# Four stages of a graph-and-attention kernel: block loads issued in another place and form, decay gates widened by POOL, expert weights broadcast by DMA, router scores on 32-column tiles

## The chip, the cores and the metric

One NeuronCore of a Trainium2 chip runs the whole program in one launch. The metric is the time of one launch on the device in microseconds (us). The engines are named as the profile names them: PE is TensorE (matmul), DVE is VectorE, ACT is ScalarE, POOL is GpSimd, and SP is SyncE, whose queue here issues nearly all DMA transfers. All data are 4-byte floats. The trace has two records for each matmul, so that "x32" in a row of PE is 16 matmuls.

## What is computed

Input `x` is 10000 rows of 512, with 10000 edges (`src`, `dst`). Four residual layers follow one another, each on a layernorm of its input:

```python
x = x + L0_gnn(layernorm(x))   # mean over in-edges, two 512x512 linear maps
x = x + L0_ffn(layernorm(x))   # 2 shared experts, 8 routed ones of width 64, the best 2 of a softmax, gelu
x = x + L1_gnn(layernorm(x))   # sum over 5000 edges, two-layer net with relu
x = x + L1_ffn(layernorm(x))   # 4 memories, 2 per token: gated delta rule over time, 8 heads of 64

def step(S, x):                # the delta rule, per memory and head
    qt, kt, vt, bt, gt = x
    S = S * jnp.exp(gt)[..., None, None]
    delta = (vt[None] - jnp.einsum('bhk,ebhkv->ebhv', kt, S)) * bt[..., None]
    S = S + kt[None, :, :, :, None] * delta[..., None, :]
    return S, jnp.einsum('bhk,ebhkv->ebhv', qt * scale, S)
```

Two routers are involved: the expert gate of `L0_ffn` (8 scores per row) and the logits of `L1_ffn` (20 per row: memory, beta and decay).

## The kernel before, in words

The program is a chain of functions, each a block of five instruction streams (one per engine) that are tied by semaphores; an engine works its stream strictly in order. `node_sums` and `edge_sums` gather and sum over edges, `project` makes keys, queries and values and scatters them into chunks of 128 tokens, `finish` gathers the outputs and applies the last projection. The change leaves these as they are and touches four others.

**`first_layer`** (L668 to L1057, 20 steps) works on 4 x 125 rows per step and overlaps four stages: (a) the node layer (`node`, L845), (c) the expert layer for the group before, (d) transposes of the next. On PE a step is, in order: down projection of the last group (`down`, L839, L840) with the transposes of x1n between its four parts, `node(0)`, the gate scores (`gates`, L850: for each of the four row groups four matmuls with 125 rows of features as weights and 8 columns of the gate matrix streaming), `node(1)` and `node(2)`, the transposes of the finished expert weights `cw` to `cwT` (L887), `node(3)`, and five times `rise` (L857, the up projection of 128 of the 640 hidden rows for 500 tokens). After each `rise` but the first comes a `widen` (L864): one matmul with the constant `spread` that copies two rows of `cwT` (one expert each) to 2 x 64 partitions, into PSUM `wide` or `small`. DVE makes the softmax and the best two from the scores (L1008 to L1028), copies `cwT` out (L1035), and multiplies the hidden rows by the widened weights in four instructions (L1047); `down` of the next step waits for these.

**`second_gnn`** (L1060 to L1320, 20 steps) is PE work throughout. Here the logits of `L1_ffn` are scored too: `logit` (L1184), 16 matmuls of 20 columns per step, eight after `node(0)` and eight after `node(1)`.

**`chunk_products`** (L1650 to L1906, 160 chunks) makes for each chunk of 128 tokens the products of keys with keys and queries (`product`, L1786), times the decay between tokens. The decay is made of the gates: DVE's `prepare` copies the chunk's 8 gates into `gall` (L1865) and widens them to 8 x 64 columns (`gu`, L1866); PE sums them along time (`dsum`, L1804); ACT takes the exponential (`dec`, L1825); DVE cuts the triangle (L1881) and multiplies the products (L1887, L1888). SP loads the chunk (L1694) and stores the result to the scratch buffers `bk` and `aq` (L1698, L1699). The products' 32x32 diagonal blocks of the first 32 chunks come back to POOL (`kg_blocks`, L1729), which inverts them by substitution: `take_off` (L1909) is a multiply (L1915) and a subtraction (L1917), for each of 31 distances m and, here, two heads at a time, as one long block of 248 instructions. The inverses go out to `inv`.

**`recur`** (L1949 to L2336, 160 steps) runs the delta rule chunk by chunk. Each step needs the chunk's inverses `c_tt`, its values `c_X`, the blocks below the diagonal `c_ad` (from `bk`), the chunk itself `c_comp`, and the products `c_qk`, all loaded by SP two chunks ahead into two buffers, and it leaves `c_O` for `orows`. PE uses `c_ad` in `below` (L2149: 16 matmuls of 32x32 tiles), and `c_X` (which POOL completes from `c_comp` at L2100) at L2200. Other matmuls of a step are L2177, L2188, L2210, L2223, L2157 and L2234. POOL inverts the blocks of the next 32 chunks meanwhile. SP's stream for one step is written out by hand, in this order (L2028 to L2048): hold, `load_t`; hold, `load_x`, which is one DMA for `c_X` (L2023) and eight for `c_ad` (L2026); three holds, `load`; hold, two stores of `c_O` (L2043); a wait until the stores of the step before landed (L2046); hold, `load_q` (L2014). In the last four steps of a group of 32, two loads of `kg_blocks` for POOL stand ahead (L2073).

```python
def load_x(c, u):
    sp.dma_start(X[u][:, :, 0:DK], heads(rows[bass.ds(c * CH, CH), V:V + D])).then_inc(x_in[u], 16)
    for e in range(4):
        for s in range(2):
            sp.dma_start(ad[u][32 * e:32 * e + 32, :, s, :], line(bk[bass.ds(c, 1), first[s], 32 * H:64 * H]).rearrange("p (b e i) -> p b e i", b=2, e=4)[:, :, e, :]).then_inc(d_in[u], 16)
```

`hold` is a wait on a semaphore followed by an empty instruction. Names in the profile carry a prefix for the function: `b_` first layer, `d_` second, `f_` products, `c_` recurrence, `kg_` tiles shared by the last two.

## Time and profile before

| | us |
|---|---|
| three timed runs, median (lowest to highest) | 7212.51 (7204.47 to 7217.73) |
| the profiled execution, its time | 7212.37 |
| its span, first to last instruction | 7210.8 |
| PE busy, matmuls | 6378.0 (88% of the span) |
| PE busy, weight loads | 3814.7 (53%) |
| DVE busy | 4018.8 (56%) |
| ACT busy | 2121.4 (29%) |
| POOL busy | 2271.9 (32%) |

The mean granted clock of PE is 0.918 of full speed. Shares of the whole span say little here, since each stage has another limit; the stages lie one after the other, and the views below are of stretches within one stage. A row of a timeline is: start, duration, engine, line of the kernel, operation, output<-inputs, shapes, and how many instructions of one kind it merges; in brackets the idle time ahead of it and what ended it. "SPq" is the DMA queue of SP, whose durations are the time an issue takes on SP, not the transfer.

### The profile page before, as it was taken

The numbers are of one execution on the slowest core, as the hardware profiler recorded it, in microseconds if no ns is written. First come the engines' busy times: TensorE is split into PE (matmuls) and PEld (weight loads), VectorE is DVE, ScalarE is ACT, GpSimd is POOL, SyncE is SP. The second block draws the span as 40 slices with busy tenths as digits, with TensorE's granted clock in tenths as the row PEclk, the third lists the DMA queues.
The fourth block names the chain that finished last, engine by engine and source line by source line (L and its number), as shares of the span: only waits on it lengthen the run. The fifth ranks groups of instructions, "written<-read, shape, count | busy, mean of one in ns | idle before, by whom it ended". The sixth has DMA issues, their size and how long they took to land. (4 is left out here: it accounts for less than half of the span.)

```text
span 7210.8 us, 149593 instructions
## 1 busy us (share of the span) xinstructions
PE 6378.0 (88%) x48274; PEld 3814.7 (53%) x48274; DVE 4018.8 (56%) x10301; ACT 2121.4 (29%) x4078; POOL 2271.9 (32%) x1461
## 2 busy tenths in 40 slices
PE   3998999999966799979999776788888889897999
PEld 1444444444422455534444444577878788785444
DVE  3775444444343445467666677654555555454655
ACT  1332111111111112111111444454544545453222
POOL 2552000000067000012222086075665657112431
PEclk8998999999988899989999999987888878888999
DMA  8875333323158667545554877845555565545664
GB/s 212 178 168 150 104 98 96 99 92 98 34 121 170 156 171 183 152 154 179 177 174 166 262 240 249 268 132 158 140 150 149 142 157 134 150 132 152 187 176 130
DMA packets 848561, 1124.97 MB, mean 156 GB/s; under 512 B 456881, under 2 KB 502841, under 8 KB 845834
## 3 DMA queue, kind: packets, MB, share of 16 engines
q1 hardware_dynamic: 624218, 782.52, 38.7%
q0 software_dynamic: 220576, 318.70, 16.6%
q10 hardware_dynamic: 3600, 22.06, 1.1%
q14 instruction: 128, 1.05, 0.0%
q8 instruction: 39, 0.64, 0.0%
HBM read 615.25 MB, written 506.89 MB: 156 GB/s over the span
## 5 line engine op out<-in xcount | busy, mean ns | idle before, releaser
L1540 PE MATMUL e_proj<-e_w,e_feat 128*125 128x512 f32 x1920 | 828.8, 595 | 32.6 <-DMA e_feat<-h3T 16.6
L1540 PEld LDWEIGHTS e_proj<-e_w,e_feat 128*125 128x125 f32 x1920 | 361.9, 189 | 498.3 <-issue 481.4
L1915 POOL TENSOR_TENSOR kg_tmp<-kg_blocks,kg_inverse 128x480 f32<-128x480 f32 (+30 forms) x248 | 483.5, 1949 | 194.7 <-DMA kg_blocks<-bk 155.4
L1917 POOL TENSOR_TENSOR kg_inverse<-kg_inverse,kg_tmp 128x480 f32<-128x480 f32 (+30 forms) x248 | 513.1, 2069 | 35.3 <-issue 0.6
L2318 DVE SCALAR_TENSOR_TENSOR c_S<-c_S,kg_total,c_sg 128x64 f32<-128x64 f32 x1280 | 273.6, 276 | 404.3 <-PE c_sg L2188 404.1
L2310 DVE TENSOR_TENSOR c_U<-c_uw,c_us 64x512 f32<-64x512 f32 x320 | 219.1, 685 | 399.9 <-PE c_us L2177 399.5
L2100 POOL TENSOR_TENSOR c_X<-c_comp,kg_gamma 128x512 f32<-128x512 f32 x160 | 177.9, 1112 | 831.1 <-DMA c_comp<-rows 811.5
L2200 PE MATMUL c_banks<-c_X,c_td 128*128 128x128 f32 x2560 | 417.8, 330 | 17.7 <-POOLq L2101 15.5
L2177 PE MATMUL c_us<-c_S,c_wq 64*128 64x64 f32 x5120 | 415.5, 308 | 11.5 <-issue 7.1
L1577 POOL DMA_INDIRECT rows<-e_row,e_ix x160 | 223.7, 1398 | 603.2 <-DVEq L1628 382.8
L2200 PEld LDWEIGHTS c_banks<-c_X,c_td 128*128 128x128 f32 x2560 | 384.9, 238 | 33.6 <-issue 20.6
L2177 PEld LDWEIGHTS c_us<-c_S,c_wq 64*128 64x128 f32 x5120 | 369.8, 214 | 55.6 <-issue 44.6
L814 POOL DMA_DIRECT2D table<-k_zero x42 | 31.7, 758 | 1111.3 <-PE b_turned L825 1106.8
L2271 ACT ACTIVATE c_uw<-c_banks 128x512 f32<-128x512 f32 x320 | 191.3, 598 | 595.4 <-PE c_banks L2200 593.5
L839 PE MATMUL b_acc<-bw_wdown,b_hid 128*125 128x512 f32 x800 | 358.9, 595 | 0.0
L857 PE MATMUL b_up<-b_featC,bw_wup 128*128 128x500 f32 x800 | 352.8, 588 | 0.0
L390 PE MATMUL a_acc<-a_w,a_feat 128*125 128x512 f32 x640 | 292.2, 612 | 55.7 <-DVE a_xin L337 55.6
L593 PE MATMUL n_total<-n_gath,n_eq 125*125 125x512 f32 x400 | 214.7, 701 | 128.9 <-DVEq L557 95.9
L845 PE MATMUL b_acc<-bw_w,b_featB 128*125 128x512 f32 x640 | 321.1, 655 | 2.6 <-DVE b_x L983 1.9
L2452 PE MATMUL g_pg<-g_wg,g_feat 128*125 128x512 f32 x640 | 292.1, 600 | 34.1 <-DMA g_feat<-h3T 21.5
L1565 ACT ACTIVATE e_row<-e_proj 125x512 f32<-125x512 f32 x240 | 126.0, 597 | 619.1 <-PE e_proj L1540 564.2
L1193 PE MATMUL d_acc<-dw_w,d_hid 128*125 128x512 f32 x640 | 291.1, 598 | 0.8 <-ACT d_hid L1251 0.8
(370 smaller groups left out, 11932.6 us busy)
## 6 DMA issues: line engine op xcount, KB each, us to landing
f_comp<-rows SPq DMA_DIRECT2D x160, 516.0 KB
c_comp<-rows SPq DMA_DIRECT2D x160, 516.0 KB
table<-k_zero POOLq DMA_DIRECT2D x42, 1024.0 KB, 7.0
bk<-f_pk SPq DMA_DIRECT2D x160, 256.0 KB
aq<-f_pq SPq DMA_DIRECT2D x160, 256.0 KB
c_X<-rows SPq DMA_DIRECT2D x160, 256.0 KB
c_qk<-aq SPq DMA_DIRECT2D x160, 256.0 KB
orows<-c_O SPq DMA_DIRECT2D x320, 128.0 KB, 3.3
```

The lines of the kernel that those rows point to most:

```text
L390: m = pe.matmul(acc[g % 2][0:R, :], feat[:, k, g * R:(g + 1) * R], w1[:, k, :], start=(k == 0), stop=(k == KC - 1))
L839: pe.matmul(acc[g % 2][0:R, :], hid[:, h, g * R:(g + 1) * R], wdown[:, h, :], start=(h == 0), stop=False)
L845: m = pe.matmul(acc[g % 2][0:R, :], featB[:, k, g * R:(g + 1) * R], w2[:, k, :], start=(k == 0), stop=(k == KC - 1))
L857: m = pe.matmul(up[h % 2][:, 0:GR], wup[:, k, h * 128:(h + 1) * 128], featC[:, k, :], start=(k == 0), stop=(k == KC - 1))
L1193: m = pe.matmul(acc[g % 2][0:R, :], hid[:, k, g * R:(g + 1) * R], w2[:, k, :], start=(k == 0), stop=(k == KC - 1))
L1540: m = pe.matmul(proj[g % 2][j][:], feat[u][:, k, g * R:(g + 1) * R], wt[:, j, k, :], start=(k == 0), stop=(k == KC - 1))
L1915: eng.tensor_tensor(t, B[:, 0:m, h0:h1, m:m + 1].to_broadcast(shape), r[:, m:m + 1, h0:h1, m:32].to_broadcast(shape), ALU.mult)
L1917: eng.tensor_tensor(r[:, 0:m, h0:h1, m:32], r[:, 0:m, h0:h1, m:32], t, ALU.subtract)
L2177: mm = pe.matmul(us[:, v, p * DK:(p + 1) * DK], wq[w][halfs[v], p, 2 * s:2 * s + 2, :].rearrange("p a i -> p (a i)"), S[s][halfs[v], p], s ...
L2200: mm = pe.matmul(yb[j][:, h, :], td[u][:, 4 * j + h, :], X[u][:, 4 * j + h, :], start=True, stop=True)
L2318: dve.scalar_tensor_tensor(S[1 - s][:, p, :], S[s][:, p, :], g.total[:, bass.ds(r * 8 + s * 4 + p, 1)], sg[:, s, p, :], ALU.mult, ALU.add) ...
L2452: mm = pe.matmul(pg[g % 2][:], feat[u][:, k, g * R:(g + 1) * R], wg[:, k, :], start=(k == 0), stop=(k == KC - 1))
```

## The change

The diff makes four edits.

1. *First layer.* `widen` and the constant `spread` go. SP stores the eight expert rows of `cwT` to a scratch buffer `shared` in DRAM, waits for it, and loads them back with two broadcast DMAs (64 partitions x 4 x 500 floats each, 512 KB) into `wideS`, which DVE's four multiplies read from SBUF. `gates` is split: `scores` multiplies the features by the gate matrix (padded to 32 columns) in four matmuls of 500 columns, each on its own 32-column strip of the array and its own 32 partitions of PSUM; ACT copies this to `flat`; after `node(0)` four matmuls with the constant `sel` add the four strips. The fourth transpose of x1n moves ahead of the last `down`.
2. *Second layer.* The logits are made in the same way: `scores` after `node(0)`, four adding matmuls after `node(1)`.
3. *Products.* `prepare` goes from DVE. ACT copies the gates into `gall`; POOL widens them into `gu`, which now has four buffers, up to four chunks ahead. POOL's `take_off` is cut into parts of four heads each, one part every second chunk from chunk 40 on, with a widening for each chunk between them.
4. *Recurrence.* `c_ad` is loaded by four DMAs in place of eight, each to all 128 partitions, and its place is right behind `load_t` at the head of the step, behind a hold on `crossfull` (the matmuls that read the buffer before).

```diff
--- first_layer, SP
+                    if c:
+                        sp.wait_ge(cwT_ready, n)
+                        sp.dma_start(shared, cwT[0:ER, :]).then_inc(s_out, 16)
+                        sp.wait_ge(s_out, n * 16)
+                        for e in range(2):
+                            sp.dma_start(wideS[64 * e:64 * e + 64], shared.rearrange("(h e) r -> e h r", e=2)[e].unsqueeze(0).to_broadcast([64, ER // 2, GR])).then_inc(s_in, 16)
--- first_layer, PE
+                    def scores():
+                        hold(pe, K, tfree, t0 + CU + 2)
+                        for k in range(KC):
+                            m = pe.matmul(wide[32 * k:32 * k + 32, 0:GR], wgate[:, k, :], featC[:, k, :], start=True, stop=True, tile_position=(0, 32 * k))
+                        m.then_inc(flatfull, 1)
                     def gates(g):
-                        for k in range(KC):
-                            m = pe.matmul(small[0:R, g * ER:(g + 1) * ER], featC[:, k, g * R:(g + 1) * R], wgate[:, k, :], start=(k == 0), stop=(k == KC - 1))
+                        m = pe.matmul(small[0:R, g * ER:(g + 1) * ER], flat[:, g * R:(g + 1) * R], sel[:], start=True, stop=True)
-                    def widen(h):
-                        pe.wait_ge(wfree, (n - 1) * NR + h + 1)
-                        if h == 0:
-                            pe.wait_ge(cwT_ready, n)
-                        pe.matmul(spreads[h % 2][:, 0:GR], spread[:, h, :], cwT[:], start=True, stop=True).then_inc(wfull, 1)
--- first_layer, DVE
-                            dve.wait_ge(wfull, (n - 1) * NR + h + 1)
+                            if h == 0:
+                                dve.wait_ge(s_in, n * 32)
                             hc = HC - NR + h
-                            dve.tensor_tensor(hid[:, hc, :], spreads[h % 2][:, 0:GR], hid[:, hc, :], ALU.mult).then_inc(wfree, 1)
+                            dve.tensor_tensor(hid[:, hc, :], wideS[:, h, :], hid[:, hc, :], ALU.mult).then_inc(wfree, 1)
...
--- chunk_products, SP
-                        hold(sp, K, dfull, c + 3)
+                        hold(sp, K, dfull, c + JB + 1)
+                        hold(sp, K, kept, c + 1)
                         load(c + JB, j)
--- chunk_products, POOL
-                for h in range(0, H, 2):
-                    for m in range(31, 0, -1):
-                        take_off(pool, g.blocks, g.inverse, g.tmp, h, h + 2, m)
+                def widen(i, j):
+                    c = i * JB + j
+                    hold(pool, K, c_in[j], (i + 1) * 16)
+                    hold(pool, K, dfull, c + 1)
+                    pool.tensor_tensor(gu[j][:], g.steps[:].unsqueeze(1).to_broadcast([128, H, SUB]),
+                                       comp[j][:, DECAY:DECAY + H].unsqueeze(2).to_broadcast([128, H, SUB]), ALU.mult)
+                    pool.drain().then_inc(gu_ready, 1)
...
+                for c in range(JB * (FB + 2), NCH):
+                    widen(c // JB, c % JB)
+                    n = c - JB * (FB + 2)
+                    e = n - 4 * len(parts)
+                    if e < 0 and n % 2 == 0:
...
+                        k = n // 2
+                        h = 4 * (k // len(parts))
+                        for m in parts[k % len(parts)]:
+                            take_off(pool, g.blocks, g.inverse, g.tmp, h, h + 4, m)
--- chunk_products, DVE
-                    dve.tensor_copy(gall[:, bass.ds(c, 1), :].rearrange("p a h -> p (a h)"), comp[j][:, DECAY:DECAY + H])
-                    dve.tensor_tensor(gu[u][:], g.steps[:].unsqueeze(1).to_broadcast([128, H, SUB]),
-                                      comp[j][:, DECAY:DECAY + H].unsqueeze(2).to_broadcast([128, H, SUB]), ALU.mult).then_inc(gu_ready, 1)
--- recur, SP
-                    for e in range(4):
-                        for s in range(2):
-                            sp.dma_start(ad[u][32 * e:32 * e + 32, :, s, :], line(bk[bass.ds(c, 1), first[s], 32 * H:64 * H]).rearrange("p (b e i) -> p b e i", b=2, e=4)[:, :, e, :]).then_inc(d_in[u], 16)
+                def load_d(c, u):
+                    for s in range(2):
+                        for b in range(2):
+                            sp.dma_start(ad[u][:, s, b, :], bk[bass.ds(c, 1), first[s], 32 * H + 128 * b:32 * H + 128 * b + 128].rearrange("a p (e i) -> (a e) p i", e=4)).then_inc(d_in[u], 16)
...
                         load_t(n + 2, u)
+                        hold(sp, K, crossfull, n + 1)
+                        load_d(n + 2, u)
                         hold(sp, K, afull, n * 2 + 2)
                         load_x(n + 2, u)
```

What the edits do to the order of an engine's instructions is read from the two programs. First PE in the loop of `first_layer`, from the last `down` on (`b_acc<-bw_wdown` is `down`, `b_acc<-bw_w` is `node`). Before:

```order
L825 MATMUL b_turned<-k_ident,b_x1n 128x125 x4
L845 MATMUL b_acc<-bw_w,b_featB 125x512 x4
L850 MATMUL b_small<-bw_wgate,b_featC 125x8 x16
L845 MATMUL b_acc<-bw_w,b_featB 125x512 x8
L887 MATMUL b_wide<-k_ident,b_cw 10x125 x4
L845 MATMUL b_acc<-bw_w,b_featB 125x512 x4
L857 MATMUL b_up<-b_featC,bw_wup 128x500 x8
L864 MATMUL b_wide<-b_cwT,b_spread 128x500
L857 MATMUL b_up<-b_featC,bw_wup 128x500 x4
L864 MATMUL b_small<-b_cwT,b_spread 128x500
```

and now:

```order
L834 MATMUL b_turned<-k_ident,b_x1n 128x125 x8
L849 MATMUL b_acc<-bw_wdown,b_hid 125x512 x5
L850 MATMUL b_acc<-bw_bdown,b_cwT 125x512
L861 MATMUL b_wide<-b_featC,bw_wgate 32x500 x4
L855 MATMUL b_acc<-bw_w,b_featB 125x512 x4
L865 MATMUL b_small<-b_sel,b_flat 125x8 x4
L855 MATMUL b_acc<-bw_w,b_featB 125x512 x8
L900 MATMUL b_wide<-k_ident,b_cw 10x125 x4
L855 MATMUL b_acc<-bw_w,b_featB 125x512 x4
L872 MATMUL b_up<-b_featC,bw_wup 128x500 x12
```

The 16 narrow matmuls have become four wide ones ahead of `node(0)` and four narrow ones behind it, and the widening matmuls between the `rise` parts are gone. Second, SP in the steady part of `recur`. Before, and then now:

```order
L2020 DMA c_tt<-inv 128x256
L2023 DMA c_X<-rows 128x8x64
L2026 DMA c_ad<-bk 32x2x32 x8
L2017 DMA c_comp<-rows 128x1032
L2043 DMA orows<-c_O 64x512 x2
L2014 DMA c_qk<-aq 128x512
```

```order
L2054 DMA c_tt<-inv 128x256
L2062 DMA c_ad<-bk 128x1x32 x4
L2057 DMA c_X<-rows 128x8x64
L2051 DMA c_comp<-rows 128x1032
L2081 DMA orows<-c_O 64x512 x2
L2048 DMA c_qk<-aq 128x512
```

The loads of `c_ad` have moved ahead of `c_X` and are four. Third, POOL in the products from chunk 40 on; before, the solve stood here alone:

```order
L1915 TENSOR_TENSOR kg_tmp<-kg_blocks,kg_inverse 128x62
L1917 TENSOR_TENSOR kg_inverse<-kg_inverse,kg_tmp 128x31x2
L1915 TENSOR_TENSOR kg_tmp<-kg_blocks,kg_inverse 128x120
L1917 TENSOR_TENSOR kg_inverse<-kg_inverse,kg_tmp 128x30x2x2
L1915 TENSOR_TENSOR kg_tmp<-kg_blocks,kg_inverse 128x174
L1917 TENSOR_TENSOR kg_inverse<-kg_inverse,kg_tmp 128x29x2x3
```

```order
L1949 TENSOR_TENSOR kg_tmp<-kg_blocks,kg_inverse 128x348
L1951 TENSOR_TENSOR kg_inverse<-kg_inverse,kg_tmp 128x29x4x3
L1789 TENSOR_TENSOR f_gu<-kg_steps,f_comp 128x512 x2
L1949 TENSOR_TENSOR kg_tmp<-kg_blocks,kg_inverse 128x448
L1951 TENSOR_TENSOR kg_inverse<-kg_inverse,kg_tmp 128x28x4x4
L1949 TENSOR_TENSOR kg_tmp<-kg_blocks,kg_inverse 128x540
L1951 TENSOR_TENSOR kg_inverse<-kg_inverse,kg_tmp 128x27x4x5
L1789 TENSOR_TENSOR f_gu<-kg_steps,f_comp 128x512 x2
```

The instructions of the solve are half as many and twice as wide, and after each part come two widenings of the gates, each of which waits for its chunk to be loaded and for PE to have read the buffer.

## Rows read from the trace of the kernel before

**Rows 1.** Windows: us, busy (instructions) of PE PEld DVE ACT POOL; clock, DMA share, GB/s
```profile
900.00:1080.00 180.00, 179.39 (x515) 80.67 (x514) 78.92 (x236) 29.44 (x45) 4.49 (x6) 0.97 0.32 100
...
5220.00:5400.00 180.00, 159.72 (x2741) 143.28 (x2742) 98.44 (x209) 85.90 (x192) 115.84 (x54) 0.81 0.56 149
```

**Rows 2.** Timeline of PE, one step of the first layer
```profile
1237.59 0.59 PE L887 MATMUL b_wide<-k_ident,b_cw 125*10 125x125 f32 x4
...
1248.25 1.10 PE L864 MATMUL b_wide<-b_cwT,b_spread 10*128 10x500 f32 x2
1249.29 3.62 PE L857 MATMUL b_up<-b_featC,bw_wup 128*128 128x500 f32 x8
...
1288.43 3.60 PE L845 MATMUL b_acc<-bw_w,b_featB 128*125 128x512 f32 x8
1291.87 4.16 PE L850 MATMUL b_small<-bw_wgate,b_featC 128*125 128x8 f32 x32
1295.88 2.05 PE L845 MATMUL b_acc<-bw_w,b_featB 128*125 128x512 f32 x2
```

**Rows 3.** Timeline of DVE in the same step
```profile
1231.50 0.18 DVE L1008 TENSOR_TENSOR b_lg<-b_small,bw_gbias 125x32 f32<-125x32 f32 x1
...
1236.48 0.19 DVE L1028 TENSOR_TENSOR b_cw<-b_ta,b_pr 125x32 f32<-125x32 f32 x1
```

**Rows 4.** Timeline of PE, one step of the second layer
```profile
2720.61 1.82 PE L1184 MATMUL d_small<-dw_wl,d_featB 128*125 128x20 f32 x16
2722.27 3.68 PE L1193 MATMUL d_acc<-dw_w,d_hid 128*125 128x512 f32 x8
```

**Rows 5.** Timeline of a quiet stretch of the products
```profile
4563.39 1.10 PE L1786 MATMUL f_kq<-f_bq 64*64 64x128 f32 x32 [0.49 <-DVEq L1890]
4563.62 0.17 DVE L1865 COPY ka_gall<-f_comp 128x8 f32 x1 [0.61 <-issue]
...
4563.70 0.68 DVE L1866 TENSOR_TENSOR f_gu<-kg_steps,f_comp 128x512 f32<-128x512 f32 x1
...
4565.48 0.41 DVE L1888 TENSOR_TENSOR f_pq<-f_kq,f_dec 128x256 f32<-128x256 f32 x1
...
4567.06 0.17 DVE L1865 COPY ka_gall<-f_comp 128x8 f32 x1 [0.50 <-issue]
```

**Rows 6.** Groups of DVE beside the solve, 4180 to 4480 us: busy us, mean ns | idle
```profile
L1881 DVE TENSOR_TENSOR f_dec<-f_dec,kg_steps 128x512 f32<-128x512 f32 x63 | 86.2, 1367 | 0.0
```

**Rows 7.** Groups of POOL by shape, whole span: busy us, mean ns | idle
```profile
L1915 POOL TENSOR_TENSOR kg_tmp<-kg_blocks,kg_inverse 128x1920 f32<-128x1920 f32 x8 | 30.3, 3784 | 1.4 <-issue 1.4
...
L1915 POOL TENSOR_TENSOR kg_tmp<-kg_blocks,kg_inverse 128x480 f32<-128x480 f32 x16 | 20.0, 1253 | 2.3
```

**Rows 8.** Timeline of SP's queue in the recurrence
```profile
5200.73 0.35 SPq L2014 DMA_DIRECT2D c_qk<-aq  x1
...
5203.08 3.95 SPq L2026 DMA_DIRECT2D c_ad<-bk  x8
...
5212.16 0.36 SPq L2014 DMA_DIRECT2D c_qk<-aq  x1
```

**Rows 9.** Waits of SP's queue, 5000 to 6000 us: us, times, longest
```profile
SPq L2046 <- DMA orows<-c_O: 229.9, 84, 4.8
```

**Rows 10.** Timeline of SP's queue where blocks for POOL are loaded
```profile
5420.64 1.35 SPq L2073 DMA_DIRECT2D kg_blocks<-bk  x2
```

**Rows 11.** Waits, 4640 to 6560 us: us, times, longest
```profile
PE c_banks L2149 <- DMA c_ad<-bk: 124.4, 73, 6.8
```

**Rows 12.** Timeline of PE, two steps of the recurrence
```profile
5407.78 1.97 PE L2177 MATMUL c_us<-c_S,c_wq 64*128 64x64 f32 x16
...
5415.29 1.11 PE L2177 MATMUL c_us<-c_S,c_wq 64*128 64x64 f32 x16
```

**Rows 13.** DMA queue, 5205 to 5208 us: packets, MB, share of 16 engines
```profile
q1 hardware_dynamic: 507, 0.05, 12.2%
```

**Rows 14.** DMA queue on the page, whole span
```profile
q1 hardware_dynamic: 624218, 782.52, 38.7%
```

More of the change, by code:

```diff
@@ L665, in early_second, with gather_rows, first_layer @@
     return E
-def first_layer(nc, K, E, y, table, w, x2, h2, tables1):
+def gather_rows(dve, K, sel, n):
+    dve.tensor_copy(sel[:], K.ident[:, 0:n])
+    for k in range(1, KC):
+        dve.drain()
+        dve.tensor_tensor(sel[:], sel[:], K.ident[:, 32 * k:32 * k + n], ALU.add)
+    dve.drain()
+def first_layer(nc, K, E, y, table, w, x2, h2, tables1, shared):
     with ExitStack() as ctx:
@@ L715, in first_layer @@
         h2rows = h2.rearrange("(n r) d -> r n d", r=R)
-        spreads = (wide, small)
         NB = NG // 2
@@ L1177, in rise, with scores @@
                         m.then_inc(hfull, 1)
+                    def scores():
+                        hold(pe, K, tfree, t0 + KC + 2)
+                        for k in range(KC):
+                            m = pe.matmul(wide[32 * k:32 * k + 32, 0:GR], wl[:, k, :], featB[1 - u][:, k, :], start=True, stop=True, tile_position=(0, 32 * k))
+                        m.then_inc(flatfull, 1)
                     def logit(g):
                         if g == 0:
-                            pe.wait_ge(tfree, t0 + KC + 2)
+                            pe.wait_ge(flat_ready, n)
                             pe.wait_ge(lfree, n)
-                        for k in range(KC):
-                            m = pe.matmul(small[0:R, g * NL:(g + 1) * NL], featB[1 - u][:, k, g * R:(g + 1) * R], wl[:, k, :], start=(k == 0), stop=(k == KC - 1))
+                        m = pe.matmul(small[0:R, g * NL:(g + 1) * NL], flat[:, g * R:(g + 1) * R], sel[:], start=True, stop=True)
                         if g == G - 1:
@@ L1211, in step @@
                     if b:
-                        logit(0)
-                        logit(1)
+                        scores()
                     if a:
@@ L1216, in step @@
                     if b:
-                        logit(2)
-                        logit(3)
+                        for g in range(G):
+                            logit(g)
                     if more:
@@ L1662, in chunk_products @@
         bq = [P.sb(f"bq{u}", [128, 4, 2, 128]) for u in range(2)]
-        gu = [P.sb(f"gu{u}", [128, H, SUB]) for u in range(2)]
+        gu = [P.sb(f"gu{j}", [128, H, SUB]) for j in range(JB)]
         dec = [P.sb(f"dec{j}", [128, H, SUB]) for j in range(JB)]
@@ L1678, in chunk_products @@
         FB = CG // JB
+        parts = shares(1150, 4)
         spans = [(0, 64), (64, 128), (128, NCH)]
@@ L1803, in step @@
                         pe.wait_ge(dec_ready, c + 1)
-                        pe.matmul(dsum[u][:], g.later[:], gu[u][:].rearrange("p h i -> p (h i)"), start=True, stop=True).then_inc(dfull, 1)
+                        pe.matmul(dsum[u][:], g.later[:], gu[j][:].rearrange("p h i -> p (h i)"), start=True, stop=True).then_inc(dfull, 1)
                 steps(pe, step)
@@ L1891, in step @@
                         dve.nop().then_inc(dec_free, 1)
-                prepare(0, 0, 0)
                 for j in range(JB):
-                    step(0, j, j >= 1, True)
-                with dve.Fori(0, NB - 2) as i:
+                    step(0, j, j >= 1)
+                with dve.Fori(0, NB - 1) as i:
                     for j in range(JB):
-                        step(i + 1, j, True, True)
-                for j in range(JB):
-                    step(NB - 1, j, True, j < JB - 1)
-                step(NB, 0, True, False)
+                        step(i + 1, j, True)
+                step(NB, 0, True)
                 dve.wait_ge(gated, len(spans))
@@ L2055, in _ @@
                 for u in range(2):
+                    load_d(u, u)
                     load_x(u, u)
```

100 lines of the change are left out of this document (54 added, 46 removed).

## The prediction, made before the changed kernel ran

> **What bounds the kernel now.** The profiled execution took 7212.37 us (span 7210.8 us) and the three timed runs have a median of 7212.51 us, so the sum below starts from 7212.4 us. The change touches four of the seven stages, and I read each one for what ends its waits last: first the table of windows, then the timeline of one steady step, then the waits.
>
> In the first layer TensorE is the bound: it is busy without a gap at an almost full clock, and its rows follow one another with no idle time [rows 1, 2]. The second layer is the same [rows 4]. So in both a matmul removed is worth its time, unless VectorE becomes late.
>
> In the products VectorE is the bound. A quiet chunk lasts 3.44 us, from one copy of the gates (L1865) to the next [rows 5]; TensorE waits for VectorE (L1890) in each chunk and then runs its 32 records. While POOL solves blocks, the multiply at L1881 takes 1367 ns, where its twin L1866 beside an idle POOL takes 0.68 us, and a chunk lasts 300 us / 63 = 4.76 us [rows 5, 6].
>
> In the recurrence the bound is SP, which issues the loads. TensorE is busy 160 of 180 us, at a clock of 0.81 [rows 1]. One cycle of SP, from one c_qk issue to the next, lasts 5212.16 - 5200.73 = 11.43 us, and 3.95 us of it are the eight c_ad issues, 0.49 us each [rows 8]. The queue's own waits name nothing but the landing of orows, 229.9 us in 1000 us, 84 times, which is one step per 11.9 us; SP never waits for a compute engine [rows 9]. TensorE waits 124.4 us for c_ad, in 73 places [rows 11], and the gaps pull its clock down: the same 16 records of L2177 take 1.97 us at the lower of the two levels (1.2 GHz) and 1.11 us at the upper [rows 12].
>
> **First layer.** Removed: the four widening matmuls per step, each 1249.29 - 1248.25 = 1.04 us [rows 2], 4.16 us per step and 20 steps: **-83 us**. The broadcast that replaces them stands on SP behind cwT. The first widening stands at 1248.25 us, 10.7 us after the transposes L887 that feed it [rows 2]; VectorE needs the wide weights only behind that, and the down projection, which reads the product, comes after the last of the four. Two transfers of 512 KB and one short write have that cover; if it is gone, VectorE stalls at its first gating multiply, and the down projection behind it is late by the rest. I cost this at nothing.
>
> The scores: 16 matmuls of 8 columns take 1295.88 - 1291.87 = 4.01 us [rows 2]. In their place stand four of 500 columns on 32-column tiles, and four of 8 columns at 4.01/16 = 0.25 us, 1.0 us. A full-width matmul of 512 columns takes 3.44/4 = 0.86 us (L845, 1288.43 to 1291.87) [rows 2]. No row shows column tiles of 32. The upper end is all four in series, 3.4 us. The nearest row is L1786: 16 matmuls (32 records) of 64x64 tiles, 128 columns each, in 1.10 us [rows 5], where in series at 0.86/4 = 0.215 us they would take 3.4 us. That is 3.1 times as fast with four tiles, so I take 3.44/3.1 = 1.1 us; the lower end is 0.86 us. The saving is 4.0 - 1.1 - 1.0 = 1.9 us, but I count it as nothing: the chain on VectorE from the logits at 1231.50 to the expert weights at 1236.48 us is followed 0.9 us later by the transposes L887, which wait for it [rows 2, 3]. That chain is started by VectorE's layernorm, not by the scores, so TensorE would reach L887 too early; at most 0.9 us x 20 = 18 us are left. The ends for this stage are -101 and -35 us (the latter if the broadcast comes 2.4 us late).
>
> **Second layer.** Two groups of eight logit matmuls, 1.66 us each (2720.61 to 2722.27 us) [rows 4]: 3.3 us per step. In their place 1.1 us of scores and four matmuls at 1.66/8 = 0.21 us, 0.8 us. Here nothing on VectorE stands between: (3.3 - 1.9) x 20 = **-28 us**. With tiles in series it is 3.4 + 0.8 - 3.3 = 0.9 us more, +18 us. The constants made at the start of both stages are under 1 us and hidden by the weight loads.
>
> **Products.** VectorE loses the copy (0.17 us), the widening (0.68 us) and the idle 0.5 to 0.6 us ahead of the copy [rows 5]; the copy on ScalarE is off the path. VectorE keeps 0.68 + 4 x 0.41 us and its gaps, about 2.9 us, and TensorE needs about as much. With POOL beside it for a part of each chunk I take 3.2 us in place of 3.5, for 60 quiet chunks: -18 us. POOL now has a widening per chunk, 512 elements wide: by the 480-element row 1.25 us. The solve is cut into 25 parts for each of two groups of four heads, one part every second chunk, chunks 40 to 139. Its price from the rows by shape: (3784 - 1253) ns / 1440 = 1.76 ns per element and 0.41 us per instruction [rows 7]. One half group has 4 x (sum over m of m(32 - m) = 5456) = 21824 elements, twice (multiply and subtract) for two groups: 87296 x 1.76 ns + 124 x 0.41 us = 205 us, or 2.05 us per chunk. With the widening and its drains and holds, some 0.4 us, POOL's pace is 3.7 us; VectorE with L1881 at 1.37 us comes to 3.7 to 4.0 us. I take 3.9: 68 chunks that took 4.76 us save 58 us, 32 that took 3.5 lose 13 us, and I take 8 us off for the places where the block loads of the solve still delay SP. In all **-55 us**; ends: -10 us (POOL at 4.3 us) and -100 us (VectorE undisturbed).
>
> **Recurrence.** Eight c_ad issues become four, ahead of the load of X, with one hold on crossfull that is met by then. What one issue of the new shape (128 partitions, 128 pieces of 128 B, three levels) costs on SP, no row shows. The lower end is the old issue, 0.49 us [rows 8]: 1.97 us less. The nearest row is the load of kg_blocks, from the same buffer bk into a rearranged tile: 1.35/2 = 0.675 us [rows 10], with no register work between its two issues. In the loop each issue has a register instruction ahead of it, for which I add 0.15 us by estimate: 4 x 0.825 = 3.3 us. So 3.95 - 3.3 = 0.65 us come off SP's cycle: 160 x 0.65 = **-104 us**. The dear end is 1.0 us an issue, at which nothing is won. What is late next is the load of comp, POOL's multiply behind it and the matmuls on X; they move up with the queue by the same 0.65 us, so the step follows SP. TensorE, idle for less, should hold its clock a little longer; the waits for c_ad should fall, since they land ahead of X. What is queued behind the moved loads on SP is X, comp, orows and qk, all earlier by 0.65 us except X, which is later by the 3.3 us and was never waited for.
>
> **Sum.** 83 + 28 + 55 + 104 = 270: 7212.4 - 270 = **6942 us**.
>
> **The rivals.** *The new issues are as cheap as the old ones* (0.49 us). The recurrence then gains 160 x 1.97 = 315 us, and some clock with it; TensorE's full-clock records say that it could follow [rows 12]. Against it speaks kg_blocks. 7212 - 166 - 315 = 6731 us, chance 0.15.
>
> *Column tiles run one after the other.* Then the second layer is 18 us worse than now in place of 28 better, and the first loses about 0.3 us a step: 6942 + 46 + 6 = 6994 us. Rows 5 speak against it, though they have both row and column tiles. Chance 0.08.
>
> *POOL becomes the bound of the products* at 4.5 us or more for a hundred chunks, each part late for the widenings behind it; the look-ahead of four chunks speaks against it. The 55 us are gone: 6997 us, chance 0.08.
>
> *Slower: the blocks land late.* In a stretch of 3 us in which c_ad was being issued, 507 packets took 12.2% of 16 engines, 11.5 ns each [rows 13]; over the whole kernel a packet of this queue took 0.387 x 16 x 7210.8 / 624218 = 71.5 ns [rows 14]. If the 512 pieces of a chunk went to four engines, they would need 1.5 us at the first price, which is hidden, and 9.2 us at the second. Against 3.3 us of issues and about 1.7 us to land, that is 4.2 us later; the earlier place gives back some 1.1 us, and 3.1 us x 160 = 496 us are added: 7212 - 166 + 496 = 7542 us. It decides from 1.0 us of lateness on (166/160), about 55 ns a packet. The low price is the one of these very packets, so I give it 0.05. The Trainium skill, DMA: Bandwidth & Descriptors, section Why a DMA increments its semaphore by 16 and not by 1, says that a transfer goes to the largest number of engines up to 16 that divides the slowest dimension of both sides; the source now has a slowest dimension of 4, which by that rule makes four engines, and no run here shows it.
>
> *The removed work was hidden anyway* in all four stages: then about 7205 us, chance 0.02; the unbroken rows of TensorE speak against it.
>
> **How the numbers follow.** The forecast has 0.62, the rivals 0.15, 0.08, 0.08, 0.05 and 0.02. About 0.2% (14 us) is what a measurement of this kernel can tell from no change. Faster: 0.62 + 0.15 + 0.08 + 0.08 = 0.93, less 0.01 for two of the bad ends together, 0.92; same 0.03; slower 0.05. The range runs from the cheap issues, 6740, to 7090 us, which takes in the dear issue (+104) with one more term lost (+46).
>
> **What would show it.** Right: no widening matmuls and a step of the first layer about 4 us shorter; 32-column scores of four in about 1.1 us; chunks of the products near 3.2 us quiet and 3.9 us beside the solve, VectorE's L1865 and L1866 gone; four c_ad issues in about 3.3 us and an SP cycle near 10.8 us, with orows still its only wait. Wrong: column scores in 3.4 us, a wait of VectorE for the broadcast, TensorE waiting for POOL's widening, c_ad issues at 0.5 or above 1 us each, or c_ad landing after TensorE wants it.

## The result, and the profile after

The changed kernel takes 6993.9 us (median of 4 runs, 6980.91 to 6997.12), against 7213.35 us before (4 runs): a ratio of 0.9695, with a 95% interval of 0.968 to 0.971. The forecast was 6942 us in a range of 6740 to 7090 us. The profiled execution took 6996.85 us, with a span of 6995.2 us and a mean granted clock of 0.933 (0.918 before). So 216 us were gained between the two profiled executions (219 us between the medians) where 270 us were forecast, and the stages show where the others stayed. Each stage is measured in both traces between the first and the last run of one instruction:

| stage, from the first to the last ... | before, us | after, us | change | forecast |
|---|---|---|---|---|
| first layer, copy of cwT (DVE) | 705.72 to 1970.50 | 698.48 to 1864.57 | -98.7 | -83 |
| second layer, write of x3n (DVE) | 2416.51 to 3076.62 | 2304.82 to 2937.36 | -27.6 | -28 |
| products, exponential of dec (ACT) | 3994.78 to 4654.97 | 3863.31 to 4466.16 | -57.3 | -55 |
| recurrence, write of c_O (DVE) | 4721.17 to 6578.78 | 4532.51 to 6363.27 | -26.8 | -104 |

Three terms came out as forecast or better; the recurrence gave a quarter of what it should have. Its SP queue, in the timeline of the changed kernel:

```profile
5007.85 0.34 SPq L2048 DMA_DIRECT2D c_qk<-aq  x1
5008.83 0.33 SPq L2054 DMA_DIRECT2D c_tt<-inv  x1
5009.42 2.92 SPq L2062 DMA_DIRECT2D c_ad<-bk  x4
5012.71 0.39 SPq L2057 DMA_DIRECT2D c_X<-rows  x1
5013.59 0.34 SPq L2051 DMA_DIRECT2D c_comp<-rows  x1
5014.23 1.33 SPq L2081 DMA_DIRECT2D orows<-c_O  x2
5019.25 0.34 SPq L2048 DMA_DIRECT2D c_qk<-aq  x1
```

The four c_ad issues take 2.92 us where the eight took 3.95 us [rows 8], so 1.03 us came off, more than the 0.65 us of the forecast. Yet this cycle, from c_qk to c_qk, is 5019.25 - 5007.85 = 11.40 us, where the one in rows 8 was 11.43 us; over the whole stage a step went from 1857.6/159 = 11.68 to 1830.8/159 = 11.51 us. The queue's own waits over 1000 us of the changed kernel say what took the place (columns: us in total, times, longest):

```profile
SPq L2084 <- DMA orows<-c_O: 292.2, 85, 5.4
```

The wait for the landing of the stores is 292.2/85 = 3.44 us a step, where it was 229.9/84 = 2.74 us [rows 9]. TensorE's waits show the other side: c_ad is late for less time (in as many places), and X, which POOL completes from comp, is late instead (waits of the changed kernel, 4450 to 6345 us, us, times, longest):

```profile
PE c_banks L2239 <- POOLq L2140: 128.7, 100, 5.4
...
PE c_banks L2188 <- DMA c_ad<-bk: 74.6, 73, 4.3
```

Before, the wait for c_ad was 124.4 us in 73 places [rows 11], and that for POOL 15.5 us in 20 places.

In the first layer the rows of TensorE (one step, timeline of the changed kernel) are now:

```profile
1237.14 1.05 PE L861 MATMUL b_wide<-b_featC,bw_wgate 128*32 128x500 f32 x8
1238.11 3.70 PE L855 MATMUL b_acc<-bw_w,b_featB 128*125 128x512 f32 x8
1241.65 0.94 PE L865 MATMUL b_small<-b_sel,b_flat 128*125 128x8 f32 x8
1242.44 3.68 PE L855 MATMUL b_acc<-bw_w,b_featB 128*125 128x512 f32 x8
1246.80 3.70 PE L855 MATMUL b_acc<-bw_w,b_featB 128*125 128x512 f32 x8 [0.68 <-DVE b_x L999]
1251.92 0.59 PE L900 MATMUL b_wide<-k_ident,b_cw 125*10 125x125 f32 x4 [1.42 <-DVEq L1045]
1252.77 3.70 PE L855 MATMUL b_acc<-bw_w,b_featB 128*125 128x512 f32 x8 [0.26 <-DVE b_x L999]
1256.31 10.22 PE L872 MATMUL b_up<-b_featC,bw_wup 128*128 128x500 f32 x24
1266.37 1.02 PE L834 MATMUL b_turned<-k_ident,b_agg 125*128 125x125 f32 x8
```

Four matmuls of 500 columns on 32-column tiles take 1238.11 - 1237.14 = 0.97 us, and the four that add the strips 0.79 us; the 16 narrow ones took 4.01 us [rows 2]. TensorE now waits 0.68 + 1.42 + 0.26 us for VectorE ahead of the transposes L900 and around them; in the step of rows 2 it did not.

In the products the timeline of TensorE shows a quiet chunk of 3942.36 - 3939.39 = 2.97 us, with no idle time left:

```profile
3939.39 1.10 PE L1835 MATMUL f_kq<-f_bq 64*64 64x128 f32 x32
3940.43 1.13 PE L1853 MATMUL f_dsum<-f_gu,kg_later 128*128 128x512 f32 x2
3941.39 1.04 PE L1828 MATMUL f_turned<-k_ident,f_comp 128*128 128x128 f32 x8
3942.36 1.10 PE L1835 MATMUL f_kq<-f_bq 64*64 64x128 f32 x32
```

Beside the solve, the windows (us; busy time and instructions of PE, PEld, DVE, ACT, POOL; clock, DMA share, GB/s) and the groups of VectorE give POOL as the busiest engine, 256 of 300 us, and 300/80 = 3.75 us a chunk (80 runs of L1918, the multiply that was L1881):

```profile
4060.00:4360.00 300.00, 242.24 (x3320) 168.52 (x3321) 218.69 (x397) 157.83 (x336) 256.20 (x172) 0.98 0.87 278
```

```profile
L1918 DVE TENSOR_TENSOR f_dec<-f_dec,kg_steps 128x512 f32<-128x512 f32 x80 | 107.0, 1338 | 64.3 <-ACT f_dec L1876 49.8 <-issue 14.5
```

### The profile page after: what moved, and what is told of

It reads as the page before. It is cut to its first block and busy times, and to the rows that moved or that the text cites. A ratio compares the mean times of both kernels' runs of the same rounds, so it can differ in the third digit from the quotient of the medians.

```text
span 6995.2 us, 147292 instructions
## 1 busy us (share of the span) xinstructions
PE 6099.6 (87%) x47474; PEld 3595.3 (51%) x47474; DVE 3840.7 (55%) x9991; ACT 2148.7 (31%) x4278; POOL 2373.7 (34%) x1494
## 5 line engine op out<-in xcount | busy, mean ns | idle before, releaser
L1951 POOL TENSOR_TENSOR kg_inverse<-kg_inverse,kg_tmp 128x480 f32<-128x480 f32 (+31 forms) x186 | 489.9, 2634 | 28.3 <-issue 2.9
L1949 POOL TENSOR_TENSOR kg_tmp<-kg_blocks,kg_inverse 128x480 f32<-128x480 f32 (+31 forms) x186 | 442.6, 2380 | 52.8 <-issue 28.2
L2216 PE MATMUL c_us<-c_S,c_wq 64*128 64x64 f32 x5120 | 388.0, 294 | 10.7 <-issue 9.8
L2216 PEld LDWEIGHTS c_us<-c_S,c_wq 64*128 64x128 f32 x5120 | 344.1, 201 | 53.1 <-issue 45.1
L855 PE MATMUL b_acc<-bw_w,b_featB 128*125 128x512 f32 x640 | 297.8, 610 | 21.3 <-DVE b_x L999 20.6
```

The lines of the kernel that those rows point to most:

```text
L855: m = pe.matmul(acc[g % 2][0:R, :], featB[:, k, g * R:(g + 1) * R], w2[:, k, :], start=(k == 0), stop=(k == KC - 1))
L1949: eng.tensor_tensor(t, B[:, 0:m, h0:h1, m:m + 1].to_broadcast(shape), r[:, m:m + 1, h0:h1, m:32].to_broadcast(shape), ALU.mult)
L1951: eng.tensor_tensor(r[:, 0:m, h0:h1, m:32], r[:, 0:m, h0:h1, m:32], t, ALU.subtract)
L2216: mm = pe.matmul(us[:, v, p * DK:(p + 1) * DK], wq[w][halfs[v], p, 2 * s:2 * s + 2, :].rearrange("p a i -> p (a i)"), S[s][halfs[v], p], s ...
```

## The experiments

Three theories stood for the recurrence. **A**: the stores of c_O land late because the loads of X and comp, 256 and 516 KB, are now issued right ahead of them. **B**: the small pieces of c_ad go to few DMA engines, and the stores queue behind them. **C**: SP is no longer the bound; the chain from comp over POOL to TensorE sets the step, and SP's longer wait is slack. The first three runs vary the number of c_ad loads and their place; with the changed kernel they make all four cases. The kernel before, timed beside e1, e2, e7 and e3, took 7205.81 us, and 7213.04 us beside the others, so the difference of a run to the changed kernel is uncertain by some 8 us; where it matters, the length of the stage in the traces stands beside it (from the first to the last write of c_O, 1830.8 us in the changed kernel).

### e1: part 4 undone

```diff
                         load_t(n + 2, u)
-                        hold(sp, K, crossfull, n + 1)
-                        load_d(n + 2, u)
                         hold(sp, K, afull, n * 2 + 2)
                         load_x(n + 2, u)
+                        hold(sp, K, crossfull, n + 1)
+                        load_d(n + 2, u)
...
-                    for s in range(2):
-                        for b in range(2):
-                            sp.dma_start(ad[u][:, s, b, :], bk[bass.ds(c, 1), first[s], 32 * H + 128 * b:32 * H + 128 * b + 128].rearrange("a p (e i) -> (a e) p i", e=4)).then_inc(d_in[u], 16)
+                    for e in range(4):
+                        for s in range(2):
+                            sp.dma_start(ad[u][32 * e:32 * e + 32, s, :, :], line(bk[bass.ds(c, 1), first[s], 32 * H:64 * H]).rearrange("p (b e i) -> p b e i", b=2, e=4)[:, :, e, :]).then_inc(d_in[u], 16)
...
-                    hold(pe, K, d_in[u], (i + 1) * 64)
+                    hold(pe, K, d_in[u], (i + 1) * 128)
```

Expected: 

> The changed kernel with part 4 undone: c_ad by eight DMAs behind X, as before. It tells what the other three parts are worth together, and is the base for the next three. By every theory the recurrence is again 1858 us in place of 1831 us: 6994 + 27 = 7021 us.

Measured: 7027.0 us (7020.27 to 7033.94; ratio to before 0.9755, 0.9738 to 0.9771). c_O from 4529.79 to 6387.44 us, 1857.7 us, as in the kernel before; the wait for the landing is 225.9/83 = 2.7 us again. So the whole of part 4 was worth 33 us by the medians and 27 us by the stage, and the other three parts 179 us, and the stages do not disturb each other: the other three have the same length as in the changed kernel.

### e2: four loads, behind X

```diff
-                        hold(sp, K, crossfull, n + 1)
-                        load_d(n + 2, u)
                         hold(sp, K, afull, n * 2 + 2)
                         load_x(n + 2, u)
+                        hold(sp, K, crossfull, n + 1)
+                        load_d(n + 2, u)
```

Expected: 

> Four DMAs for c_ad, but behind X, between the loads of X and comp, where the eight stood. Theory A (the stores of c_O land late because X and comp, 772 KB, are now issued right ahead of them): SP's wait for the landing falls from 3.4 us to about 2.7 us as before, SP's cycle from 11.4 to 10.7 us, 160 x 0.7 = 112 us: 6880 us. Theory B (the pieces of c_ad go to four engines, and the stores queue behind them): the pieces are now nearer to the stores, the wait stays at 3.4 us or grows: 6994 to 7050 us. Theory C (the chain from comp over POOL to TensorE sets the step, SP's wait is slack): no change, 6994 us.

Measured: 6893.05 us (6889.9 to 6897.31; ratio 0.9567, 0.9551 to 0.9583). SP's timeline and its waits over 1000 us:

```profile
5004.38 0.34 SPq L2048 DMA_DIRECT2D c_qk<-aq  x1
5004.98 0.34 SPq L2054 DMA_DIRECT2D c_tt<-inv  x1
5005.69 0.39 SPq L2057 DMA_DIRECT2D c_X<-rows  x1
5006.34 2.99 SPq L2062 DMA_DIRECT2D c_ad<-bk  x4
5010.20 0.34 SPq L2051 DMA_DIRECT2D c_comp<-rows  x1
5010.84 1.30 SPq L2081 DMA_DIRECT2D orows<-c_O  x2
5014.73 0.34 SPq L2048 DMA_DIRECT2D c_qk<-aq  x1
```

```profile
SPq L2084 <- DMA orows<-c_O: 235.6, 90, 5.1
```

The cheaper issues stay (2.99 us), the landing wait is back at 235.6/90 = 2.62 us, and this cycle is 10.35 us; over the stage, 1731.0 us, a step takes 10.89 us. With the same four loads, nothing but their place costs 101 us (100 us by the stage). That is A, within 13 us of its number; B and C fall.

### e7: eight loads, at the head

```diff
-                    for s in range(2):
-                        for b in range(2):
-                            sp.dma_start(ad[u][:, s, b, :], bk[bass.ds(c, 1), first[s], 32 * H + 128 * b:32 * H + 128 * b + 128].rearrange("a p (e i) -> (a e) p i", e=4)).then_inc(d_in[u], 16)
+                    for e in range(4):
+                        for s in range(2):
+                            sp.dma_start(ad[u][32 * e:32 * e + 32, s, :, :], line(bk[bass.ds(c, 1), first[s], 32 * H:64 * H]).rearrange("p (b e i) -> p b e i", b=2, e=4)[:, :, e, :]).then_inc(d_in[u], 16)
...
-                    hold(pe, K, d_in[u], (i + 1) * 64)
+                    hold(pe, K, d_in[u], (i + 1) * 128)
```

Expected: 

> Eight DMAs for c_ad at the head of the step, ahead of X. Theory A: the issues take 4.0 us in place of 2.9 us and the landing still takes 3.4 us, so each step is 1.1 us longer: 6994 + 175 = 7170 us. Theory B: the pieces go over all engines again, the wait falls back to 2.7 us: 6994 + 160 x 0.4 = 7058 us. Theory C: no change, 6994 us.

Measured: 7129.76 us (7116.69 to 7142.14; ratio 0.9894, 0.9877 to 0.9911). The landing wait is long although the loads are the old ones, the waits of SP's queue over 1000 us:

```profile
SPq L2084 <- DMA orows<-c_O: 283.8, 79, 5.0
```

283.8/79 = 3.6 us. The place alone, with eight loads, costs 7130 - 7027 = 103 us, as much as with four (6994 - 6893 = 101 us). The number of loads is worth 136 us at the head (7130 to 6994) and 134 us behind X (7027 to 6893). By the stages (1968.0 us in e7) the place costs 110 and 100 us, and the number is worth 137 and 127 us. So the two halves of part 4 add, to within 10 us: four loads for eight gain some 130 us, and the head of the step gives some 100 us of it back.

### e3: the wait for the landing moved

```diff
                         load(n + 2, u)
+                    if late:
+                        sp.wait_ge(o_out[1 - u], (i if u else i - 1) * 32)
+                        sp.nop().then_inc(o_free, 1)
                     if d:
                         hold(sp, K, oready, n + 1)
...
-                    if d and b:
-                        sp.wait_ge(o_out[u], i * 32)
-                        sp.nop().then_inc(o_free, 1)
```

(`late` is false in the first three steps, which have no store to wait for.)

Expected: 

> The changed kernel, with SP's wait for the landing of the stores of c_O moved into the next step, behind the load of comp (c_O has two buffers, so VectorE needs it a whole step later). Theories A and B: SP's cycle loses its 3.4 us and is 8.0 us, TensorE's own pace of about 9.3 us takes over: 160 x (11.5 - 9.4) = 336 us less, 6658 us. Theory C: SP's wait was slack, less than 30 us are won, 6965 us or more.

Measured: 6725.19 us (6715.76 to 6734.39; ratio 0.9337, 0.9321 to 0.9352). SP's waits over 1000 us:

```profile
SPq L73 <- DVE c_kd L2376: 155.2, 88, 4.6
```

The landing is gone from SP's waits, and SP now waits for VectorE, so that SP's queue has time to spare in most steps. c_O goes from 4526.73 to 6082.38 us: 9.78 us a step, where 9.4 us was expected. C falls for good: SP's wait was the bound in the changed kernel. That it was so before as well is not tested by itself; e1, with the same wait and the same step as the kernel before, speaks for it. The mean granted clock of the whole run is 0.954.

### e8: the stores issued ahead of X and comp

```diff
+                    if d:
+                        hold(sp, K, oready, n + 1)
+                        for s in range(2):
+                            sp.dma_start(orows[bass.ds(n * CH - 2 * CH + SUB * s, SUB), :], O[u][halfs[1 - s]]).then_inc(o_out[u], 16)
+                    if more:
                         hold(sp, K, afull, n * 2 + 2)
                         load_x(n + 2, u)
...
                         load(n + 2, u)
-                    if d:
-                        hold(sp, K, oready, n + 1)
-                        for s in range(2):
-                            sp.dma_start(orows[bass.ds(n * CH - 2 * CH + SUB * s, SUB), :], O[u][halfs[1 - s]]).then_inc(o_out[u], 16)
```

Expected: 

> The changed kernel with the two stores of c_O issued ahead of X and comp, right behind c_ad; the wait for their landing stays where it was. Theory A (they landed late because of X and comp ahead of them): nothing large stands ahead of them and 1.9 us of issues stand between them and the wait, so SP waits for under 1 us, its cycle falls below 9.5 us and the step to about 10 us: 160 x 1.5 = 240 us less, 6755 us. Rival: the landing takes 3.4 us by itself, the wait falls only by the 1.9 us of issues put in between and X and comp come later by the stores: step about 10.8 us or more, 6880 us or more.

Measured: 6722.75 us (6719.96 to 6737.68; ratio 0.9327, 0.9311 to 0.9344). The DMA view has the median time from issue to landing of these stores, over 4800 to 5800 us. The changed kernel, e2, e7 and e8, in this order:

```profile
orows<-c_O SPq DMA_DIRECT2D x168, 128.0 KB, 3.8
```

```profile
orows<-c_O SPq DMA_DIRECT2D x180, 128.0 KB, 3.3
```

```profile
orows<-c_O SPq DMA_DIRECT2D x157, 128.0 KB, 4.0
```

```profile
orows<-c_O SPq DMA_DIRECT2D x202, 128.0 KB, 2.4
```

A store of 128 KB takes 2.4 us when nothing large was issued just ahead of it, 3.3 us when comp was, 3.8 to 4.0 us when X and comp were. This is A by its own measure. The DMA queue shows what the stores meet: how much of 16 engines the packets of SP's queue took in the 2 us from the first store's issue, in one step of the changed kernel (from 5014.2 us) and then of e8 (from 5006.2 us); the packets' own times can add up to a little over 100%:

```profile
q1 hardware_dynamic: 854, 0.54, 104.5%
```

```profile
q1 hardware_dynamic: 290, 0.16, 39.9%
```

In a step of e7 it is 101.1%, and in one of e2 79.8%: the long landings meet full engines, the short one does not. Whether the stores wait in SP's queue or only share engines that are busy was not separated; all packets of these stretches are of SP's queue either way. The time of e8 is that of e3, and the stage too (1556.9 and 1555.7 us): once the landing is off SP's path, both come to the same next bound.

### e4: POOL's solve later, its stores by SP

```diff
-                    n = c - JB * (FB + 2)
+                    n = c - JB * (FB + 2) - 8
...
-                    elif 0 <= e < 4:
...
-                        for q in range(2):
-                            pool.dma_start(inverses(inv, 0, q)[:, 8 * e:8 * e + 8], g.inverse[halfs[q], 8 * e:8 * e + 8].rearrange("p j h i -> p j (h i)")).then_inc(r_out, 16)
+                    elif e == 0:
+                        pool.drain().then_inc(solved, 1)
--- SP, the last four chunks
+                    if j == 0:
+                        sp.wait_ge(solved, 1)
+                    for q in range(2):
+                        sp.dma_start(inverses(inv, 0, q)[:, 8 * j:8 * j + 8], g.inverse[halfs[q], 8 * j:8 * j + 8].rearrange("p j h i -> p j (h i)")).then_inc(r_out, 16)
```

The profile of the changed kernel had shown two places where TensorE waits long for POOL's widening. The first is POOL's wait for the blocks, in the waits from 3980 to 4012 us:

```profile
POOL kg_tmp L1949 <- DMA kg_blocks<-bk: 19.4, 1, 19.4
...
PE f_dsum L1853 <- POOLq L1791: 16.8, 1, 16.8
```

The second are POOL's stores of the inverses, in TensorE's timeline:

```profile
4391.58 2.08 PE L1853 MATMUL f_dsum<-f_gu,kg_later 128*128 128x512 f32 x2 [6.81 <-POOLq L1791]
...
4410.01 2.07 PE L1853 MATMUL f_dsum<-f_gu,kg_later 128*128 128x512 f32 x2 [4.23 <-POOLq L1791]
```

Expected: 

> The changed kernel with two moves in the products: POOL asks for the blocks 8 chunks later, so that they have landed, and SP, not POOL, stores the inverses, during the last four chunks. Theory: the chunk of 26.4 us behind POOL's wait for the blocks and the four of 9 to 11 us around POOL's stores, in which the widenings stand behind POOL's other work, fall to about 4 us each: 22 + 24 us less, of which the moved stores give some back, 6955 us. Rival: the transfers themselves take the time from the chunk loads wherever they stand: less than 10 us, 6985 us or more.

Measured: 6972.23 us (6960.57 to 6977.35; ratio 0.9669, 0.9653 to 0.9685), 22 us less than the changed kernel. The products (first to last exponential) went from 602.9 to 570.1 us, 33 us less, and the stretch from there to the first c_O from 66.3 to 73.6 us, so that the moved stores gave 7 us back. Between the two expectations: the four long chunks at the stores are gone (3.0 us each), but the three chunks in which the blocks are loaded still take 10.2, 6.9 and 7.4 us. There POOL's wait was only part of it. The kernel before, with no widening on POOL, has the same three at its block loads (10.7, 6.9 and 6.7 us), so what is left comes with the loads and not with the change.

### e9: the old gates in the first layer

```diff
-                        m = pe.matmul(small[0:R, g * ER:(g + 1) * ER], flat[:, g * R:(g + 1) * R], sel[:], start=True, stop=True)
+                        for k in range(KC):
+                            m = pe.matmul(small[0:R, g * ER:(g + 1) * ER], featC[:, k, g * R:(g + 1) * R], wgate[:, k, 0:ER], start=(k == 0), stop=(k == KC - 1))
...
-                        scores()
```

Expected: 

> The changed kernel with the expert scores of the first layer by the old 16 narrow matmuls; the weights still come by DMA. As predicted (the gain of the scores is lost to the softmax chain on VectorE): 0 to 0.9 us a step, at most 18 us, 6994 to 7012 us. Rival: the scores gave their 2.2 us a step (5.2 us were gained where 4.2 us were forecast): 44 us, 7038 us.

Measured: 7003.65 us (6996.87 to 7007.8; ratio 0.9708, 0.9692 to 0.9725); 9.8 us more by the medians, with intervals that overlap. In the two traces the first layer differs by 1170.5 - 1166.1 = 4.4 us, 0.2 us a step. The matmuls themselves save 3.41 - 0.97 - 0.79 = 1.65 us in the step below (1243.35 to 1246.76 us), and the transposes have no wait:

```profile
1243.35 3.56 PE L860 MATMUL b_small<-bw_wgate,b_featC 128*125 128x8 f32 x32
1246.76 8.81 PE L855 MATMUL b_acc<-bw_w,b_featB 128*125 128x512 f32 x16
1255.41 0.59 PE L893 MATMUL b_wide<-k_ident,b_cw 125*10 125x125 f32 x4
```

The time that the scores free is spent waiting for VectorE, as forecast. (The 4.01 us of rows 2 were read where the granted clock of the stretch is 0.84, so some of it ran at the lower level; over the 19 full steps of the kernel before, these matmuls took 3.41 to 4.20 us.)

### e5: both moves together

The edits of e3 and e4 in one kernel. Expected: 

> The moved wait and the later solve together, the candidate that should beat both kernels. If their gains add: e3_wait_moved's time less what e4_solve_later gives against the changed kernel, 6725 - 40 = 6685 us.

Measured: 6701.35 us (6697.79 to 6707.09; ratio 0.9292, 0.9276 to 0.9307). e3 gained 269 us on the changed kernel and e4 22 us; 6994 - 291 = 6703 us. By the medians they add, and the expectation was too low by what e4 itself fell short; in the traces less cleanly, as the products are 35 us shorter than in e3, the stretch behind them 9 us longer and the recurrence 13 us longer (1568.9 us), for which no cause was looked for. This is the fastest kernel measured here. Its windows in the recurrence, and the first of them in the changed kernel below:

```profile
5061.00:5241.00 180.00, 162.32 (x3206) 144.99 (x3203) 117.64 (x239) 99.75 (x224) 108.67 (x57) 0.93 0.71 190
5700.00:5880.00 180.00, 167.69 (x3503) 149.65 (x3503) 110.72 (x265) 109.76 (x245) 37.52 (x37) 0.97 0.67 183
```

```profile
5061.00:5241.00 180.00, 153.94 (x2722) 137.65 (x2718) 86.57 (x205) 84.49 (x190) 93.00 (x52) 0.83 0.62 168
```

TensorE is busy 162 to 168 of 180 us at a granted clock of 0.93 to 0.97, where the changed kernel has 154 us at 0.83, and its wait for POOL's X from 4600 to 6000 us fell from 101.5 to 26.9 us. So TensorE is near its own pace; that it alone is the bound now was not tested.

## Why the prediction was right, and where it was not

**First layer.** The broadcast cost nothing, as forecast: VectorE's gating multiplies wait for ScalarE, never for the transfer (waits of VectorE, 800 to 1800 us):

```profile
DVE b_hid L1064 <- ACT b_hid L941: 129.0, 48, 3.5
```

That the scores would gain almost nothing because of VectorE's chain is shown by e9 (4.4 us where 0 to 18 were allowed). The term was still too small, 99 us in place of 83. By e9, which has everything but the scores, removing the widening gave 1264.8 - 1170.5 = 94.3 us, 4.96 us in each of 19 steps in place of 4.16. About 0.5 us of the 0.8 is in the rows: three up projections run together in 1266.37 - 1256.31 = 10.06 us, 3.35 us each, where with a widening behind them they took 3.55 and 3.45 us, as the timeline of the kernel before has it:

```profile
1252.84 1.10 PE L864 MATMUL b_small<-b_cwT,b_spread 10*128 10x500 f32 x2
...
1254.78 3.52 PE L857 MATMUL b_up<-b_featC,bw_wup 128*128 128x500 f32 x8
1258.23 1.10 PE L864 MATMUL b_wide<-b_cwT,b_spread 10*128 10x500 f32 x2
```

(1249.29 [rows 2] to 1252.84, and 1254.78 to 1258.23). The rest is spread over the transposes (0.2 us a step), the down projections (0.1 us) and others.

The granted clock has a part in this that nobody forecast. From 900 to 1800 us, in e9 and then in the changed kernel:

```profile
900.00:1800.00 900.00, 900.00 (x2743) 430.83 (x2742) 430.76 (x1277) 152.11 (x236) 22.50 (x30) 0.97 0.39 114
900.00:1800.00 900.00, 863.88 (x2526) 385.15 (x2525) 434.07 (x1294) 159.19 (x248) 22.44 (x30) 1.00 0.39 114
```

In e9 TensorE never idles and spends some of the time at the lower level; in the changed kernel it idles for 36 us and stays at the upper one (2.4 GHz), and the node matmuls take 605 ns where they take 658 ns in e9. So the waits for VectorE take back more than the scores save by themselves: they take what the clock gives as well.

**Second layer.** Right within 1 us (27.6 us for 28). The scores take 0.97 us for 1.1, so column tiles do run side by side, and that rival falls.

**Products.** The sum is right (57 for 55) by terms that are not, so that the two meet is luck. The quiet chunk came to 2.97 us, TensorE's own pace, and not 3.2 (and the 3.44 us of rows 5 are one chunk; the first 39 took 3.55 us each before). Beside the solve it is 3.75 us for 3.9, with POOL as the bound at about the price worked out from its rows. Counted from exponential to exponential, the quiet chunks at both ends gave 30 us where 18 were forecast, and the 97 chunks beside the solve 61 where 45 were. What took back the difference: the four chunks at the block loads became 10 us longer (39.4 us for 29.3; the sum had 8 us for the loads on SP), and the four around POOL's stores 24 us longer (38.2 for 14.4), for which the sum had nothing (the kernel before stores at other chunks, and loses some 13 us there). The widenings are now queued on POOL behind its wait for the blocks and behind its stores, and with four buffers TensorE runs dry there; that TensorE would wait for POOL's widening stood among the prediction's own signs of being wrong. e4 shows 33 us of it. The prediction asked what is queued behind a waiting SP and VectorE, but not what is queued behind POOL's own wait and stores. L1918 beside POOL takes 1338 ns, as before (1367 [rows 6]; 0.68 us for the twin of the same shape beside an idle POOL [rows 5]), while L1924 and L1925, which take one input from PSUM, stay at 419 and 414 ns (0.41 us beside an idle POOL [rows 5]). The Trainium skill, GPSIMD Engine Reference, Specifications, says that GpSimd shares its SBUF interfaces with VectorE and contends with instructions of two SBUF inputs; these three rows agree.

**Recurrence.** The step that failed is "*so 0.65 us come off SP's cycle*". The issue price itself was not the trouble: it came out better than forecast, 2.92 us for 3.3. The sum held the rest of SP's cycle fixed, among it the 2.7 us wait for the landing of orows, although the prediction had named that as SP's only wait. That wait is not a constant: it grew by 0.7 us, and a step became 0.17 us shorter in place of 0.65. It depends on what SP issued ahead of the stores, and the new order takes the c_ad issues, some 3 us in which X's pieces drained, out from between X and comp. e2 and e7 separate the two: the issues were worth some 130 us and the place minus some 100 us. So the time came out inside its range although its largest term, 104 us, gave 27. "*X is later and was never waited for*" was true and beside the point; what mattered was who came behind X. The rival of late blocks has fallen: in the changed kernel, in a stretch of c_ad pieces and a few others, 557 packets took 18.0% of 16 engines for 2.7 us (14 ns each), near the low price of rows 13:

```profile
q1 hardware_dynamic: 557, 0.09, 18.0%
```

How many engines these loads use the rows do not settle; at this price it does not matter. By the semaphore updates in the traces the last piece of a chunk landed 4.5 us after the first issue (median), where it was 5.2 us before.

The clock rose a little, as was said: with the landing off the path (e3) the mean granted clock of the run went from 0.933 to 0.954. That it is the gaps of TensorE that pull it down, as the prediction has it, the runs do not show. In the first layer it was the other way (e9 without a gap 0.97, the changed kernel with gaps 1.00), and in the second layer, from 2340 to 2890 us, TensorE has no gap and the clock is 1.00. What decides stays open.

## What to carry to other kernels

A queue that waits for the landing of its own stores has a cycle of issues plus a transfer, and the transfer's length depended here on what that queue had issued just before; when loads move, work out again what stands ahead of each store that is waited for. Better, take the wait off the path: where the buffer is doubled, wait for the store of the step before, one step later; here this was worth some 270 us, where the new place and number of the loads together were worth 27 to 33 us. And when work that others wait for every step moves to an engine with long jobs and waits of its own, list each of these, and ask how many steps of look-ahead it eats.

## What was not expected of the hardware

Two stores of 128 KB each took 2.4, 3.3, or 3.8 to 4.0 us to land, by what the same queue had issued ahead of them (nothing large, 516 KB, or 772 KB). Four matmuls of 500 columns on 32-column tiles took 0.97 us together, against 0.86 us for one matmul of 512 columns on the whole array, so about 3.5 times as fast as in series. And a TensorE that idled for 36 of 900 us kept the upper level of its clock throughout, while one without a gap in nearly the same work had 0.97 of it on average.
